# A long convolution with its operands exchanged: batches stationary, Toeplitz matrices moving

## The diff under test

Each channel's batches become the stationary operand, 32 columns, and its Toeplitz matrix the moving one. The output of a channel then has batches on the partitions, so four channels take the four groups of 32 partitions, and 16 channels fill a bank as before. ScalarE copies the bank to SBUF, TensorE transposes its four blocks of 128x128 into another bank, with the turn of one chunk issued behind the products of the next, and VectorE copies that bank over `Y`. The two rings of four banks take all eight banks of PSUM.

```diff
@@ -3270,10 +3270,13 @@
 
     nc = core.nc
     s = Scope(nc, "conv")
-    CH = 512 // B
-    LANES4 = 4
-    ps = [s.psum(f"ps{k}", [T, CH, B]) for k in range(LANES4)]
-    y_psum, y_stored = s.sem("y_psum"), s.sem("y_stored")
+    CH = 16
+    CHUNKS = D // CH
+    BUF = 4
+    by_batch = s.lanes("by_batch", [128, CH // 4, T])
+    ps = [s.psum(f"ps{k}", [128, CH // 4, T]) for k in range(BUF)]
+    turned_ps = [s.psum(f"turned_ps{k}", [T, CH // 4, 4, B]) for k in range(BUF)]
+    y_psum, y_read, turned, y_stored = s.sem("y_psum"), s.sem("y_read"), s.sem("turned"), s.sem("y_stored")
     Yd = Y[:].rearrange("t b d -> t d b")
     with nc.Block() as block:
         @block.sync
@@ -3283,20 +3286,45 @@
 
         @block.tensor
         def _(pe):
-            for c in range(D // CH):
-                if c >= LANES4:
-
-                    pe.wait_ge(y_stored, c - LANES4 + 1)
-                for k in range(c * CH, (c + 1) * CH):
-                    last = pe.matmul(ps[c % LANES4][:, k % CH, :], toeplitz[:, k, :], Yd[:, k, :], start=True, stop=True)
+            def convolve(c):
+                if c >= BUF:
+
+                    pe.wait_ge(y_read, c - BUF + 1)
+                for i in range(CH):
+                    d = c * CH + i
+                    last = pe.matmul(ps[c % BUF][i % 4 * B:(i % 4 + 1) * B, i // 4, :], Yd[:, d, :], toeplitz[:, d, :], start=True, stop=True)
                 last.then_inc(y_psum, 1)
+
+            def turn(c):
+                pe.wait_ge(y_read, c + 1)
+                if c >= BUF:
+
+                    pe.wait_ge(y_stored, c - BUF + 1)
+                for i in range(CH // 4):
+                    last = pe.transpose(turned_ps[c % BUF][:, i].rearrange("t j b -> t (j b)"), by_batch[c % 2][:, i, :], core.ident[:])
+                last.then_inc(turned, 1)
+
+            for c in range(CHUNKS + 1):
+                if c < CHUNKS:
+                    convolve(c)
+                if c:
+                    turn(c - 1)
+
+        @block.scalar
+        def _(act):
+            for c in range(CHUNKS):
+                act.wait_ge(y_psum, c + 1)
+                if c >= 2:
+
+                    act.wait_ge(turned, c - 1)
+                act.activation(by_batch[c % 2][:], ps[c % BUF][:], ACT.Copy).then_inc(y_read, 1)
 
         @block.vector
         def _(dve):
-            for c in range(D // CH):
-                dve.wait_ge(y_psum, c + 1)
-                dve.tensor_copy(Yd[:, c * CH:(c + 1) * CH, :], ps[c % LANES4][:]).then_inc(y_stored, 1)
-            dve.wait_ge(y_stored, D // CH)
+            for c in range(CHUNKS):
+                dve.wait_ge(turned, c + 1)
+                dve.tensor_copy(Yd[:, c * CH:(c + 1) * CH, :], turned_ps[c % BUF][:].rearrange("t i j b -> t (i j) b")).then_inc(y_stored, 1)
+            dve.wait_ge(y_stored, CHUNKS)
     s.close()
 
 
```

## The program it belongs to

```python
def s4d(x, log_dt, A_re, A_im, C_re, C_im, D_skip):      # x: [batches, L, D]
    ...
    K = 2.0 * jnp.einsum('dn,dnl->dl', dC, powers).real
    n = 2 * L
    Kf = jnp.fft.rfft(K, n=n, axis=-1)
    xf = jnp.fft.rfft(x, n=n, axis=1)
    y = jnp.fft.irfft(xf * Kf.T[None], n=n, axis=1)[:, :L]
    return y + x * D_skip
```

## Where the time went without the edit

| | |
|---|---|
| time, median of 3 runs | 2344.5 us |
| profiled execution, its time | 2345.34 us |
| its span (core 1, the slowest of 8) | 2343.5 us |
| spans of the eight cores | 2272.6 to 2343.5 us |
| TensorE passes busy | 1608.3 us (69%) |
| TensorE weight loads busy | 1270.0 us (54%) |
| VectorE busy | 1373.6 us (59%) |
| convolution on core 1, first pass to last copy's start | 638.6 to 693.4 us |

### Profiler output for the unedited kernel

One profiled execution on the slowest core, in us unless ns is written; L12 is line 12 of the kernel. 1 busy time (PEld: TensorE's weight loads), 2 busy tenths in 40 slices (PEclk: granted clock), 3 DMA queues, 4 the chain that ended last, 5 costly groups with the idle time before them and its releaser, 6 DMA issues. The chain is left out here.

```text
span 2343.5 us, 35110 instructions; the slowest of 8 cores (2272.6 to 2343.5 us)
## 1 busy us (share of the span) xinstructions
PE 1608.3 (69%) x12122; PEld 1270.0 (54%) x12122; DVE 1373.6 (59%) x4639; ACT 730.2 (31%) x1895; POOL 828.8 (35%) x1125
## 2 busy tenths in 40 slices
PE   5989847777686748866428787766795206657668
PEld 4777735545484547753226666646685205546446
DVE  2577789999626653448964444545344984343342
ACT  2445523333203302323313323222342004323242
POOL 1799836666505413650021111112464600020200
PEclk9999955565557756877657778765787658778779
DMA  3000022200020010111002000003112000202000
GB/s 76 2 2 3 4 58 59 42 6 6 12 82 1 1 41 21 39 37 41 0 2 85 5 6 5 5 10 89 44 57 68 0 0 11 81 19 90 1 1 6
DMA packets 69280, 65.36 MB, mean 28 GB/s; under 512 B 20120, under 2 KB 62192, under 8 KB 68720
## 3 DMA queue, kind: packets, MB, share of 16 engines
q1 hardware_dynamic: 60608, 49.46, 7.8%
q0 software_dynamic: 5616, 12.79, 2.0%
q10 hardware_dynamic: 2880, 0.86, 0.2%
HBM read 51.29 MB, written 11.80 MB: 27 GB/s over the span
## 5 line engine op out<-in xcount | busy, mean ns | idle before, releaser
L429 POOL TENSOR_TENSOR L1x_ss<-L1x_ss,neghalf 128x2 f32<-128x2 f32 x32 | 22.6, 706 | 234.3 <-DVE L1x_ss L793 234.3
L3083 DVE MATCH_REPLACE8 topk_W<-topk_m,topk_W 128x120 f32<-128x120 f32 x384 | 98.2, 267 | 0.0
L1256 DVE TENSOR_REDUCE L0self_mpad<-L0self_bank 128x8 f32<-128x1024 f32 x64 | 75.4, 1219 | 29.7 <-PE L0self_bank L1085 29.7
L476 PE MATMUL L1x_bank<-L1x_q,L1x_k 32*120 32x128 f32 x1024 | 80.0, 302 | 0.0
L3080 DVE MAX8 topk_m<-topk_W 128x8 f32<-128x120 f32 x384 | 79.7, 269 | 0.0
L1193 ACT ACTIVATE L0self_PT<-L0self_bank 128x1024 f32<-128x1024 f32 x64 | 65.5, 1024 | 41.1 <-PE L0self_bank L1100 41.1
L842 DVE COPY L1x_k<-L1x_bank 128x480 f32<-128x480 f32 x32 | 21.0, 658 | 96.0 <-PE L1x_bank L567 96.0
L1100 PE MATMUL L0self_bank<-L0self_mT,L0self_sel 32*128 32x128 f32 x1024 | 74.5, 283 | 0.8 <-DVE L0self_mT L1271 0.4
L476 PEld LDWEIGHTS L1x_bank<-L1x_q,L1x_k 32*120 32x120 f32 x1024 | 67.0, 197 | 11.0 <-issue 6.4
L3012 PE MATMUL topk_bank<-topk_wf,topk_cT 128*128 128x512 f32 x64 | 62.6, 1079 | 11.7 <-ACT topk_cT L3048 11.7
L1100 PEld LDWEIGHTS L0self_bank<-L0self_mT,L0self_sel 32*128 32x128 f32 x1024 | 62.3, 187 | 13.8 <-DVE L0self_mT L1271 6.7
(11 more groups left out here) (819 smaller groups left out, 5077.7 us busy)
## 6 DMA issues: line engine op xcount, KB each, us to landing
toeplitz<-s4d_kernel SPq DMA_DIRECT2D x8, 1024.0 KB, 9.0
L2experts_table<-in_L_experts SPq DMA_DIRECT2D x8, 514.5 KB, 7.4
L3experts_table<-in_L_experts SPq DMA_DIRECT2D x8, 514.5 KB, 8.8
L0ffn_W<-in_L_experts_w SPq DMA_DIRECT2D x1, 4096.0 KB
L1ffn_W<-in_L_experts_w SPq DMA_DIRECT2D x1, 4096.0 KB
L0ffn_rows<-X SPq DMA_DIRECT2D x1, 2048.0 KB, 7.1
L1ffn_rows<-X SPq DMA_DIRECT2D x1, 2048.0 KB, 9.0
L1ffn_rows<-L1ffn_xn SPq DMA_DIRECT2D x8, 256.0 KB, 2.4
```

The lines of the kernel that those rows point to most:

```text
L429: pool.tensor_tensor(ss[:], ss[:], core.neghalf[:, 0:2], ALU.pow).then_inc(norm_ready, 1)
L476: last = pe.matmul(scores[0:K, j, c * T:(c + 1) * T], k4[rows, c, :], q4[rows, c, :], start=True, stop=True)
L1256: dve.tensor_reduce(mpad[half][:, own, 0:4], scores[:, own, :].rearrange("t j (c k) -> t j c k", k=T), AX.X, ALU.max).then_inc(max_ready[h ...
L3083: dve.match_replace(W[:, h, :], m8[:, q, h, :], src[:, h, :], TAKEN).then_inc(R.taken, 1)
```

## Measured

The kernel now needs 1.6% less time.

The kernel with the change took 2313.23 us, the median of four runs (2304.22 to 2327.19), against 2344.68 us (2342.32 to 2348.87) for the kernel before. The ratio is 0.9841 with an interval of 0.9804 to 0.9878, which is 37 us less (29 to 46 us); it leaves out the run of 2327.19 us, in which one die was disturbed, and counts a fifth run of 2300.34 us that the median does not. The forecast was 2314 us, 2303 to 2325 us.

What follows compares the result with a forecast made beforehand. TensorE's 256 convolution passes were taken to set the pace; 54.8 us would become 31.4 us at the lower clock or 17 us at full clock, 23 or 38 us less; 30 us less gave 2314 us, range 2303 to 2325 us.

Steps and rivals of the forecast that it cites:

- That TensorE sets the stage and the saving reaches the end: Convolution: TensorE's 256 passes fill 54.8 us, VectorE waits for them, and a closing barrier passes the saving on every core.
- The price of a pass: Convolution: 40.8 ns a pass at clock 1.00, four overlapping; 256 passes take 10.4 us, or 20.9 us at half the clock.
- The clock: Convolution: granted clock rises part of the way from 0.50, as 128 moving columns keep the array fuller; 30 us less.
- the sum for the full clock throughout: Convolution at full clock: 10.4 + 4.3 + 2 = 17 us, 38 us less, kernel 2306 us.
- The added work: Convolution: 32 added transposes, 8.5 us at the lower clock, 4.3 us at the full; VectorE's copies stay, ScalarE's run beside TensorE.
- The last chunk's extra chain: End of the convolution: ScalarE, a transpose and the copy one after another, about 2 us more than the one copy before.
- That the film stage would start warmer: Film stage after the convolution: expected to start at a little higher clock, within the 30 us less.
- The way to slower that was named: Convolution: strided stationary operand or row groups keep passes at 214 ns; 10.5 us more, 2355 us; slower by over 0.3%: 0.04.

## Afterwards

### Why the prediction was right, and which of its steps were off

**The main cause.** Before, each of 256 passes waited for a weight load of 128 columns: 214 ns at granted clock 0.50, 54.8 us in all. The change loads 32 columns a pass. With the old operands and only 32 columns of each matrix loaded, the pass fell to 56 ns at the same clock, which shows the load as the bound (the rows of output fell with it). The change pays for the short load with 128 moving columns in place of 32. With its four row groups (the groups of 32 output partitions) used one behind the other, so that next to nothing of them overlaps, the stage still fell from 55.9 to 27.7 us, by the shorter load and the clock that rises with it; with the groups in turn it is 17.5 us. So, taken in this order, 28.2 of the 38.4 us come with load and clock, and 10.2 us from the overlap of the groups. Load and clock can be told apart in the run with the groups one behind the other: a pass took at most 142 ns there while the clock was still 0.50, and 78 ns at 1.00.

**That TensorE sets the stage and the saving reaches the end: right.** The stage lost 38.4 us on the slowest cores' traces, and the kernel 37 us (29 to 46). The medians of the longer and the shorter die fell by 36.4 and 42.3 us between the two profiled executions. Single cores do not show it: other stages moved them by more than that.

**The price of a pass: near at the full clock, too high at the lower one, and its reason only part of the cause.** The forecast took 40.8 ns at clock 1.00 from a group of equal form in another stage, and the run showed 37 ns. For the lower clock it doubled that to 82 ns; measured over the first 64 passes it is 57 ns. Halving the clock did not double the pass. The forecast laid the low price to four passes overlapping, as one lasts 283 ns. But with the four row groups used one behind the other a pass lasted 273 ns too and one started every 78 ns: a long pass is no sign of this overlap, and the shorter load and the clock had taken most of the 214 ns away without it.

**The clock: right in direction, earlier than forecast.** The forecast counted on a rise part of the way and set 30 us between 23 us (0.50 throughout) and 38 us (1.00 throughout). The clock reached 1.00 about 5 us after the first pass, and six of the eight chunks ran there, so the stage's 38.4 us lie at the upper end. They reach the sum for the full clock throughout although the first 64 passes ran at 0.50, because the passes at both levels and the end of the stage were cheaper than forecast, and because the stage before, with its last copy, is 55.9 us long and not the 54.8 us of its passes. The reason given, that 128 moving columns keep the array fuller, is not tested by itself: with the old operands and 32 columns loaded the clock rose as well, to 0.99, with 32 moving columns a pass. The mis-sized term is the stage's gain, 30 us forecast and 38.4 us measured. That the forecast time of 2314 us lies within 1 us of the median of 2313.23 us is partly luck: the ratio stands for 2307 us.

**The added work: right in size.** Transposes take 0.60 us a chunk at the full clock and 1.04 us for the first chunk, at the lower one, some 5.2 us in all (4.3 us forecast at the full clock, 8.5 us at the lower). The copies stay at 1.06 us each and hide behind TensorE. The last chunk's extra chain is 1.4 us where 2 us were forecast: from the last product's start to the last copy's it is 647.6 to 649.4 us, 1.8 us, against 693.0 to 693.4 us, 0.4 us, before; the 1.8 us hold the last transposes, which the forecast counts among the 32 too.

**That the film stage would start warmer: wrong.** Five microseconds after the convolution the clock is at 0.50 again, while TensorE waits 7.6 us for the first norms, and in the 10 us from 660 us it is at 0.57 on core 5. Before, on core 1, it was at 0.52 and then 1.00 in the two 5 us from 705 us.

**The way to slower that was named: it did not happen, and half of its mechanism exists.** It feared that the strided operand or the row groups keep passes at 214 ns. Without overlap of the groups a pass still took only 78 ns. Stride does so on the moving side: 128 moving columns at 512 bytes from each other took 217 ns at clock 0.99 (50 us for 230 passes), the same count side by side 118 ns a pass over its whole run, some of it at 0.50, and 112 ns at the full clock. The change puts the strided operand on the stationary side, where its 32 columns left the pass at 37 ns. The Trainium skill, "SBUF — State Buffer", says in its note on SBUF cachelines that consecutive accesses reach full bandwidth within a 16-byte line and pay for each new line; by that rule columns at 512 bytes pay every time, and the two runs agree, 217 against 118 ns.

The Trainium skill, "TensorEngine Tiling (Array Packing)", section Performance Considerations, advises the exchange of stationary and streaming operands with 4x column tiling when the streamed side has 32 columns, with up to 4x in its table of theoretical speedups. The traces agree with the advice, not with the full factor: one group against four in turn is 78 against 37 ns, 2.1 times. What bounds the 37 ns is not shown.

### What to carry to other kernels

Where every product has a new stationary matrix and few moving columns, compare the time per pass with the weight load before looking at the columns moved: here the load of 128 columns set the pace, and loading the narrow operand instead removed most of the stage, even before the row groups overlapped. When operands change sides, look at which one is strided, because 128 strided moving columns cost as much at the full clock as the old load did at half of it. An estimate at another clock is better taken from rows at that clock than from a factor of two.

### What the runs showed of the hardware that was not expected

- Passes do not scale alike with the granted clock. With four groups in turn a pass took 57 ns at 0.50 and 37 ns at 1.00; with 32 columns loaded and 32 strided columns moved it took 56 and 55 ns. Per strided column moved that is about 1.7 ns, as with 128 of them (217 ns at clock 0.99).
- A pass with 128 moving columns took 78 ns at clock 1.00 with a load of 32 columns and no turn of the groups. With a load of 128 columns and moving columns side by side it took 112 ns.
- The old operands with 32 of 128 columns loaded also reached clock 0.99 while only 32 columns moved a pass, where the kernel before, its TensorE busy for 54.8 us, stayed at 0.50. Why is not shown.
